# Two mixture-of-experts layers on one core: the output gate row stored with each token and applied in the expert stage, and the sums read back in eight parts

**Trace summary.** One profiled execution on the slowest core, in us unless ns is written; L12 is line 12 of the kernel. 1 busy time (PEld: TensorE's weight loads), 2 busy tenths in 40 slices (PEclk: granted clock), 3 DMA queues, 4 the chain that ended last, 5 costly groups with the idle time before them and its releaser, 6 DMA issues. The chain is left out here.

```text
span 1026.6 us, 15560 instructions
## 1 busy us (share of the span) xinstructions
PE 670.6 (65%) x4446; PEld 516.3 (50%) x4446; DVE 615.1 (60%) x2179; ACT 384.4 (37%) x876; POOL 523.5 (51%) x610
## 2 busy tenths in 40 slices
PE   3989999998412799999999307556665544444420
PEld 2456666666311699898888304434443333333310
DVE  1588877776587676666655287569997322222115
ACT  1767777774100355555555203134432211111100
POOL 4232565333500488888888433032231788888860
PEclk9999999999555799999999758968666656555565
DMA  5700333300000133333333530042331233333339
GB/s 148 224 1 2 95 96 97 87 20 12 21 0 5 28 43 43 44 44 44 44 44 44 101 82 0 1 108 68 81 83 39 62 52 51 51 52 52 53 32 245
DMA packets 102685, 61.52 MB, mean 60 GB/s; under 512 B 18976, under 2 KB 97872, under 8 KB 102608
## 3 DMA queue, kind: packets, MB, share of 16 engines
q0 software_dynamic: 24960, 20.24, 13.9%
q1 hardware_dynamic: 73488, 38.24, 13.7%
q10 hardware_dynamic: 4160, 2.10, 0.8%
HBM read 35.35 MB, written 25.20 MB: 59 GB/s over the span
## 5 line engine op out<-in xcount | busy, mean ns | idle before, releaser
L1356 POOL DMA_INDIRECT acc<-ysc,idx x72 | 115.9, 1609 | 30.8 <-issue 17.9
L1349 POOL DMA_INDIRECT gath<-hx,idx x72 | 72.7, 1010 | 77.2 <-DMA hx<-gateT 54.9
L1411 PE MATMUL ps<-w2s,hid_e 128*128 (+1 forms) x832 | 111.7, 277 | 0.4 <-ACT hid_e L1453 0.3
L2142 POOL DMA_INDIRECT acc<-ysc,idx x64 | 101.2, 1581 | 20.1 <-issue 19.5
L1411 PEld LDWEIGHTS ps<-w2s,hid_e 128*128 128x128 f32 x832 | 101.0, 192 | 3.6 <-issue 1.2
L665 DVE SCALAR_TENSOR_TENSOR qk<-ps,ex 128x1024 f32<-128x1024 f32 x64 | 78.2, 1222 | 25.4 <-ACT ex L582 25.3
L870 PEld LDWEIGHTS ps<-qk 128*128 128x128 f32 x512 | 63.2, 194 | 54.3 <-issue 43.7
L580 ACT ACTIVATE ex<-ps 128x1024 f32<-128x1024 f32 x64 | 65.6, 1024 | 55.3 <-PE ps L861 54.8
L1393 PE MATMUL ps<-gT,w1t 128*128 128x128 f32 x576 | 82.4, 287 | 3.4 <-issue 1.6
L1453 ACT ACTIVATE hid_e<-ps,b1t 128x128 f32<-128x128 f32 x288 | 81.9, 374 | 0.7 <-PE ps L1393 0.7
L870 PE MATMUL ps<-qk 128*128 128x128 f32 x512 | 75.4, 291 | 7.3 <-DVE am L659 7.3
(11 more groups left out here) (394 smaller groups left out, 1567.3 us busy)
## 6 DMA issues: line engine op xcount, KB each, us to landing
acc<-zt SPq DMA_DIRECT2D x4, 2112.0 KB, 10.0
accs<-acc SPq DMA_DIRECT2D x16, 512.0 KB, 7.3
hx<-rows SPq DMA_DIRECT2D x8, 384.0 KB, 2.8
gath<-hx,idx POOLq DMA_INDIRECT x136, 2.6
acc<-ysc,idx POOLq DMA_INDIRECT x136, 3.3
x_sb<-in_L_attn_x_dram ACTq DMA_DIRECT2D x4, 512.0 KB, 8.0
w1s<-in_L_ffn_W_dram SPq DMA_DIRECT2D x1, 2048.0 KB, 9.5
hx<-rows SPq DMA_DIRECT2D x8, 256.0 KB, 2.4
```

Of the source, the lines that this page charges most:

```text
L1349: eng.indirect_dma_start(out=gath[:, m % RING, :], out_offset=None, in_=hx0, in_offset=bass.IndirectOffsetOnAxis(ap=idx0[:, m:m + 1], axis ...
L1356: eng.indirect_dma_start(out=acc0[n % 2], out_offset=bass.IndirectOffsetOnAxis(ap=idx0[:, n:n + 1], axis=0), in_=ysc[:, n % 4, :], in_offs ...
L1411: last = eng.matmul(ps[:, 3 + q % 2, 0:D], hid[:, q % 2, k, :], w2, start=(k == 0), stop=(k == FK - 1))
L2142: eng.indirect_dma_start(out=acc[k % 2], out_offset=bass.IndirectOffsetOnAxis(ap=idx[:, e:e + 1], axis=0), in_=ysc[:, r % 2, k, :], in_off ...
```

**Old kernel.**

- time, median of 3 runs: 1028.82 us (1027.8 to 1030.39)
- the profiled execution's own time: 1028.32 us
- its span: 1026.6 us
- PE busy: 670.6 us (65%)
- DVE busy: 615.1 us (60%)
- POOL busy: 523.5 us (51%)
- ACT busy: 384.4 us (37%)
- software DMA queue: 20.24 MB, 13.9% of 16 engines
- hardware DMA queue q1: 38.24 MB, 13.7% of 16 engines

**Computes.**

```python
h = _layernorm(x, axis=-1) * (1 + cb) + sb
x = x + gb * _L0_ffn_ref(h, ...)      # gb: one row of 128 per batch entry
...
h = _layernorm(x, axis=-1) * (1 + cb) + sb
x = x + gb * _L1_ffn_ref(h, ...)

# layer 0: 8 experts of width 512, 2 tokens' places per token in all
out = jnp.einsum('es,esd->sd', gate, y) + shared
# layer 1: 64 experts of width 64, 8 per token, at most 128 tokens each
out = jax.ops.segment_sum(vals * flat_w[:, None], flat_t, num_segments=T) + shared
```

**Change tried.** The table rows of both layers become 128 numbers longer: gb stands at the end of each token's row. It is stored there in the attention stage of layer 0, by two DMAs per table from the broadcast row in SBUF, after the row stores of chunks 4 and 5. Every gather brings it along, and the multiplication by the token's weight takes it as a third operand. The multiplication by gb after the read-back is gone from both layers, and both read-backs, with the additions, the moments and the output store, go in eight parts of four tiles, not four parts of eight. The first gather of layer 0 now waits for the zeroing and the gate stores.

```diff
-        ld_acc = [sem(f"ld_acc{q}") for q in range(4)]
+        PARTS = 8
+        ld_acc = [sem(f"ld_acc{q}") for q in range(PARTS)]
...
-        HW0, HXW = D + E0, D + E1
+        HW0, HXW = D + E0 + D, D + E1 + D
...
                     for rows_z, zeroed_rows in ((hx0, acc0_zeroed), (hx, acc_zeroed)):
-                        eng.dma_start(rows_z[T:T + SPARE, :], zt[:, 0:rows_z.shape[1]]).then_inc(zeroed_rows, 16)
+                        w = rows_z.shape[1] - D
+                        eng.dma_start(rows_z[T:T + SPARE, 0:w], zt[:, 0:w]).then_inc(zeroed_rows, 16)
+                        eng.dma_start(rows_z[T:T + SPARE, w:w + D], zt[:, 0:D]).then_inc(zeroed_rows, 16)
                     for i in range(NC):
                         eng.wait_ge(rows_ready, i + 1)
                         eng.dma_start(hx0_v[:, i * 4:i * 4 + 4, 0:D], rows[:, i % 2, :, :]).then_inc(hx0_stored[i % 2], 16)
+                        if 4 <= i < 6:
+                            rows_v, gated_rows = ((hx0_v, acc0_zeroed), (hx_v, acc_zeroed))[i - 4]
+                            eng.wait_ge(gates_ready, 1)
+                            for b in range(B):
+                                n = slice(b * NT // B, (b + 1) * NT // B)
+                                w = rows_v.shape[2] - D
+                                eng.dma_start(rows_v[:, n, w:w + D],
+                                              grow[:, (i - 4) * B + b, 1:2, :].to_broadcast([P, NT // B, D])
+                                              ).then_inc(gated_rows, 16)
...
+                        eng.wait_ge(acc0_zeroed, 96)
                         eng.wait_ge(hx0_gates, 16)
                         for m in range(LEAD):
                             gather(m)
-                        eng.wait_ge(acc0_zeroed, 48)
...
-                            eng.tensor_scalar(ysc[:, n % 4, :], yb[:, q % 2, :], gath[:, n % RING, ds(D + e, 1)], None,
-                                              ALU.mult).then_inc(f_done, 1)
+                            eng.scalar_tensor_tensor(ysc[:, n % 4, :], yb[:, q % 2, :], gath[:, n % RING, ds(D + e, 1)],
+                                                     gath[:, n % RING, D + E0:HW0], ALU.mult, ALU.mult).then_inc(f_done, 1)
...
-                NQ0 = NT // 4
+                NQ0 = NT // PARTS
...
-                        for q in range(4):
-                            a0 = accs[:, 0, q * NQ0:(q + 1) * NQ0, :]
+                        for q in range(PARTS):
                             eng.wait_ge(both_added, q + 1)
-                            a0c = a0.rearrange("p (c k) d -> p c k d", k=4)
-                            step(eng.tensor_tensor(a0c, a0c,
-                                                   grow[:, q * B // 4, 1:2, None, :].to_broadcast([P, NQ0 // 4, 4, D]),
-                                                   ALU.mult))
                             xs = x_sb[:, q * NQ0:(q + 1) * NQ0, :]
-                            step(eng.tensor_tensor(xs, xs, a0, ALU.add))
+                            step(eng.tensor_tensor(xs, xs, accs[:, 0, q * NQ0:(q + 1) * NQ0, :], ALU.add))
                             moments_of(eng, step, range(q * NQ0, (q + 1) * NQ0))
...
-                            last = eng.tensor_scalar(ysc[:, r % 2, k, :], bank(3)[:, k * P:(k + 1) * P],
-                                                     gath[:, r % 4, k, e:e + 1], None, ALU.mult)
+                            last = eng.scalar_tensor_tensor(ysc[:, r % 2, k, :], bank(3)[:, k * P:(k + 1) * P],
+                                                            gath[:, r % 4, k, e:e + 1], gath[:, r % 4, k, D + E1:HXW],
+                                                            ALU.mult, ALU.mult)
...
-            NQ = NT // 4
+            NQ = NT // PARTS
...
-                    for q in range(4):
+                    for q in range(PARTS):
                         eng.wait_ge(ld_acc[q], 64)
                         a0, a1 = (accs[:, a, q * NQ:(q + 1) * NQ, :] for a in range(2))
                         step(eng.tensor_tensor(a0, a0, a1, ALU.add))
-                        step(eng.tensor_tensor(a0.rearrange("p (c k) d -> p c k d", k=4), a0.rearrange("p (c k) d -> p c k d", k=4),
-                                               grow[:, B + q * B // 4, 1:2, None, :].to_broadcast([P, NQ // 4, 4, D]),
-                                               ALU.mult))
                         xs = x_sb[:, q * NQ:(q + 1) * NQ, :]
                         eng.tensor_tensor(xs, xs, a0, ALU.add).then_inc(res_ready, 1)
```

More of the change, by code:

```diff
@@ L134, in build @@
         hx_v = hx[0:T, :].rearrange("(n p) c -> p n c", p=P)
-        zt = sb("zt", [P, HXW])
+        zt = sb("zt", [P, HXW - D])
         acc0_zeroed = sem("acc0_zeroed")
@@ L1108, in _ @@
                         eng.wait_ge(gateT_ready, 1)
-                        eng.dma_start(hx0_v[:, :, D:HW0], gateT[:, :, :]).then_inc(hx0_gates, 16)
+                        eng.dma_start(hx0_v[:, :, D:D + E0], gateT[:, :, :]).then_inc(hx0_gates, 16)
                     @block.gpsimd
@@ L1808, in build @@
             xn = st("xn4", [P, 2, 4, D])
-            rows = st("rows", [P, 2, 4, HXW])
+            rows = st("rows", [P, 2, 4, D + E1])
             h4 = st("h4", [P, 2, CHUNK])
@@ L1861, in body @@
                         eng.wait_ge(w_ready, i + 3)
-                        eng.dma_start(hx_v[:, ds(i * 4, 4), :], rows[:, u, :, :]).then_inc(hx_stored[u], 16)
+                        eng.dma_start(hx_v[:, ds(i * 4, 4), 0:D + E1], rows[:, u, :, :]).then_inc(hx_stored[u], 16)
                     load_weights(0, 0)
@@ L2058, in body @@
                         eng.wait_ge(h4_ready, i + 1)
-                        eng.scalar_tensor_tensor(rows[:, u, :, D:HXW], tmpv[:, :, :], SCALE,
+                        eng.scalar_tensor_tensor(rows[:, u, :, D:D + E1], tmpv[:, :, :], SCALE,
                                                  wsum[:, :, None].to_broadcast([P, 4, E1]),
@@ L2123, in _ @@
                 def _(eng):
-                    eng.wait_ge(acc_zeroed, 48)
+                    eng.wait_ge(acc_zeroed, 96)
                     for r in range(-3, RE):
@@ L2327, in _ @@
                                           ).then_inc(ld_acc[q], 16)
-                    for q in range(4):
+                    for q in range(PARTS):
                         eng.wait_ge(res_ready, q + 1)
                         eng.dma_start(out_v[:, q * NQ:(q + 1) * NQ, :], x_sb[:, q * NQ:(q + 1) * NQ, :]).then_inc(st_out, 16)
-                    eng.wait_ge(st_out, 64)
+                    eng.wait_ge(st_out, 16 * PARTS)
                 @block.vector
```

**After the run.** New time over old: 0.9913, so faster.

The changed kernel took 1020.16 us (median of 5 runs, 1019.46 to 1022.63), the kernel before beside it 1029.74 us. The ratio is 0.9913, 95% interval 0.9887 to 0.9939: 9.6 us faster.

What follows compares the result with a forecast made beforehand. GpSimd's unbroken issue was taken to bound the expert stage, VectorE the end between the layers, DMA the tail once the multiplications go; 7.9 + 1.4 = 9.3 us, 1028.8 - 9.3 = 1019.5 us, range 1015 to 1025.

Steps and rivals of the forecast that it cites:

- The longer rows and the third operand cost nothing: Expert stages: 512 extra bytes per token cost GpSimd nothing, the DMA engines have room, VectorE's scaling with a third operand counts 0.
- Between the layers, 7.9 us: Read-back between the layers, where VectorE sets the end: 4.9 us from multiplications plus 3.0 us from eighths saved.
- four multiplications: Between the layers: taking out four VectorE multiplications of 1.23 us saves 4.9 us.
- the earlier start with eighths: Between the layers: first sum earlier by 1.8 us of loading and 1.2 us of GpSimd add, together 3.0 us.
- the one addition to x: Between the layers: took 3.41 instead of 1.22 us beside a GpSimd add; may return in smaller pieces, so nothing counted.
- At the end of the kernel, 1.4 us: Tail: only the gap before the last store goes, about two columns of 0.68 us, saving 1.4 us.
- the bytes bound this stretch: Tail: without the multiplications the DMA sets the pace, 6.3 MB must pass; of VectorE's further 3.7 us little is gained.

**Why the prediction was right in its sum and wrong in two of its terms.**

The kernel became 9.6 us faster, where 9.3 us were forecast (1019.5 us against 1020.16 measured). The cause is that the multiplication by the gate after the read-back is gone. With the gate in the rows and the read-back left in four parts the kernel took 1020.17 us, ratio 0.9922 to the kernel before; with eight parts alone and the multiplication kept it took 1029.27 us, ratio 1.0004. So the eight parts add nothing that the total shows. That the total came so close is in part luck: the forecast placed its 9.3 us in two stretches, between the layers and at the end, and these two became 7.8 us shorter in the profiled executions (6.8 and 1.0).

**The longer rows and the third operand cost nothing: right.** GpSimd's gathers took 1003 and 980 ns after the change, 1010 and 980 before, though a row grew by 512 bytes; they landed 0.3 us later (2.9 against 2.6 us), and TensorE's waits for gathered rows in layer 0 did not grow (7.7 us before, 6.7 after). With the long rows stored and gathered but unused the kernel took 1028.56 us, ratio 1.0009 (0.9988 to 1.0031). In layer 0 VectorE's scaling rose from 286 to 352 ns each, in layer 1, where its first input is in PSUM, it stayed at 343 ns. The 72 x 66 ns = 4.8 us did not lengthen the stage, 245.7 us before and 244.0 after from the first gather to the first load; VectorE's wait for TensorE ahead of these tiles fell from 33.7 to 29.8 us.

**Between the layers, 7.9 us were forecast and 6.8 measured, and the two sides of that sum were both off.** The prediction took 4.9 us for four multiplications and 3.0 us for the earlier start with eighths, and nothing for the one addition to x that took 3.41 instead of 1.22 us, since it could come back in smaller pieces.

- Taking out the multiplications was worth 7.1 us, not 4.9. With the gate in the rows and four parts, the stretch from the first load to the end of the moments fell from 29.95 to 22.83 us: 4 x 1.23 for the multiplications and 2.2 for the long addition, which is back at 1.23 us. That addition started 0.02 us after GpSimd began adding the two sums of the next quarter (591.13 to 593.47 us) and ended 1.09 us after GpSimd did. With one wait more in the kernel before, so that GpSimd's second addition began only when VectorE's was done, that addition took 1.22 us; but two later VectorE operations met GpSimd instead, 3.27 and 3.39 us long, and the kernel took 1031.63 us against 1028.81. Without the multiplications the rhythm of the two engines is one of turns: VectorE works 3.6 us per quarter, and a load pair arrives every 3.6 us, so VectorE's additions fall where GpSimd waits for data or is done. The section "Who interferes with whom" of the Trainium skill's page "SBUF — State Buffer" says that a VectorE instruction with two SBUF inputs and a GpSimd instruction that reads SBUF exclude each other, and the second to issue waits for the first to end. The traces agree: 1.22 us alone, 3.41, 3.27 and 3.39 us beside GpSimd, each ending 1.1 us after GpSimd's addition, and the moments' instructions, with one input, took their 1.65 us beside GpSimd as well as alone.
- The eighths were worth -0.3 us there, not +3.0 (23.12 us with them, 22.83 without). The start did come 3.2 us earlier (5.2 against 8.3 us after the first load). But VectorE's chain from its first addition to its last moments took 17.9 us in eighths and 14.5 in quarters. Of the 3.4 us, about 1.9 are fixed cost: a round of four tiles took 2.04 us, two of them 4.08, where eight tiles at once took 3.61, four times over. Another 1.1 is an addition of 1.77 us beside GpSimd, and 0.5 a wait for GpSimd's second sum. With the multiplication kept the eighths gave their start back too: three additions of 1.63 instead of 0.69 us and 2.7 us of fixed cost, less the long addition, made the stretch 30.2 us against 29.95. The section on the TRN2 errata of the Trainium skill's page "VectorE: DVE Perf Modes" gives a float32 `tensor_tensor` of N elements (N + 151)/0.96 ns; an estimate from it is that cutting one in two costs 0.16 us more. The traces agree, 1.22 us for 1024 elements and 0.69 for 512.

The missed 2.2 us and the 3.3 us by which the eighths were overrated leave 1.1 us, the difference between 7.9 and 6.8; that they cancel so far is luck. The step that failed is the reading of the early start as a gain: a chain that is busy to its end gains from an early start only if it stays as short. Leaving out the long addition was half right: in eighths one addition met GpSimd again, for 1.1 us, in quarters none did.

**At the end of the kernel, 1.4 us were forecast and 1.0 measured, which is little more than the 0.7 us by which this stretch differs between profiles of kernels that share it (24.2 to 24.9 us).** VectorE there no longer sets the pace: before the change its last operation ended 21.1 us after the first load, after it 18.9 us, and each part waits for its load. The DMA view shows 290 GB/s while loads run and about 345 GB/s while stores run, without the gap that stood before the last store. That fits the prediction's reading that the bytes bound this stretch and that only a part of VectorE's time is won. Stores issued from the ScalarE queue, ahead of the remaining loads, made the last stretch 24.0 us against 23.7: the first store was issued 8 us earlier, and VectorE's last part began 2.3 us later. With the multiplication gone and four parts the stretch took 22.9 us, 1.8 less than before; with eight parts and the multiplication kept it took 23.5. In these single profiles either half of the change shortens it, and both together won no more than one. In the profile of the changed kernel the rate falls to 159 to 224 GB/s for three slices of 0.7 us soon after the start of the loads, and with the stores on the ScalarE queue to 203. The four-part run doesn't show it, nor does the eight-part kernel with the multiplication kept (271 GB/s or more there); its cause is open.

**What is left, 1.2 us before the first read-back, is open.** The kernel before reached its first load at 581.57 us in one execution and, with that stretch unchanged, at 580.88 and 586.61 us in two others, and the changed one at 580.41, so the mark itself says little. But from the first gather of layer 0 to that load it took 245.7, 245.4 and 245.2 us with the short rows, and 244.0, 244.5, 244.7 and 244.4 us in the four kernels with the long ones, among them the one that gathers the gate and doesn't use it. So the long rows, or the wait that now stands ahead of the first gather, may have won about 1 us there; no run tells which, and the prediction has no term for it. The stretch between the read-backs was equal, 390.4 and 390.5 us, and 390.7 to 391.5 in the other five kernels.

**What to carry to other kernels.**

An elementwise pass behind a reduction can often be folded into an operation further up that already multiplies, and it paid here, where the engine of the late pass ended last and the engine of the early one had idle time: look at both stretches. Cutting a pipeline into smaller parts brings its start forward but adds a fixed cost to every operation, so if the last engine is busy without a break from first part to last, compare the earlier start with parts x fixed cost before counting it. Where VectorE and GpSimd both add from SBUF, look in the timeline for an operation two or three times as long as its twins: that time is removed by a rhythm in which they take turns, and a single added wait can make it worse.

**What the runs showed of the hardware beyond expectation.**

A two-input operation of VectorE on 128x1024 float32 took 1.22 us alone and 3.27 to 3.41 us when a GpSimd addition of 2.34 us was under way. The reverse happened too: in the changed kernel GpSimd additions of 1.26 us took up to 1.76 us beside VectorE's, and the last one of the kernel before took 3.35 instead of 2.34 us.

Scaling with a scalar and a second SBUF input took 352 ns for 128 elements where the same with the scalar alone took 286 ns; with the first input in PSUM both took 343 ns.

An indirect gather of 128 rows took GpSimd 1.01 us at 544 bytes per row, 1.00 at 1056, and 0.98 at both 768 and 1280.

Repeated executions of one kernel on one core spread by up to 10 us (1025.53 to 1035.47 us over 19 runs of the kernel before). In the profiled execution with eight parts alone, the 5 us by which it reached the first read-back late lie ahead of the first gather (341.4 against 335.9 us in the kernel before), and in the first 300 us its granted TensorE clock was 0.90, against 0.91 in the kernel before and 0.92 in the changed one. A difference of 3 us is thus read from stretches or from the median of many runs, not from one total.
